# Attention scores of two heads in one pass over the TensorE array, on 64 rows each

## The chip, the core and the metric

The kernel runs on one core of a Trainium2 chip. A core has a matrix engine (TensorE, PE in the rows; its weight loads are shown apart as PEld), VectorE (DVE), ScalarE (ACT), GpSimd (POOL), and a queue, SyncE (SP), that starts transfers. The engines run their own instruction lists in order and meet at semaphores. The metric is the device time of one execution, in microseconds (us); less is better.

## What is computed

For each of 16 images of 512 channels by 1024 positions: group norm, a product with the qkv weights, attention with 8 heads of 64 channels, a projection, and the residual.

```python
xn = ((xg - mean) * rsqrt(var + EPS)).reshape(b, c, s)
xn = xn * norm_g[None, :, None] + norm_b[None, :, None]
qkv = einsum('oc,bcs->bos', qkv_w, xn) + qkv_b[None, :, None]
q, k, v = split(qkv, 3, axis=1)          # each (b, 8 heads, 64, 1024)
w = einsum('bhct,bhcs->bhts', q * scale, k * scale)
w = softmax(w, axis=-1)
a = einsum('bhts,bhcs->bhct', w, v).reshape(b, c, s)
h = einsum('oc,bcs->bos', proj_w, a) + proj_b[None, :, None]
return xf + h
```

## The kernel before

All float32 operands of the large products are split into two float16 numbers, hi and lo, and a product is the sum hi·hi + lo·hi + hi·lo; so a dense product of 128x128x512 is three matmuls of 512 columns.

Work is cut into steps. A step `t` of 64 in a batch (one image) handles one tile of attention: 128 queries of one head against all 1024 keys. Even tiles are of the first, odd tiles of the second head of a pair of heads; 16 steps are a pair. What an engine does in a step is written out by hand in its `batch` function; a loop runs it over the images, with the first and the last image peeled off. The names in the rows are these.

- **Scores** (`score_tile`, L319): four matmuls of 512 columns into `scores`, a PSUM tensor with room for two tiles. Their operands are stacked: `q_st` holds q_hi of a head on 64 rows and q_lo on the other 64, `k_st` holds k_hi (or k_lo) twice, so one matmul of all 128 rows makes two of the products, and four make the tile, lo·lo included. TensorE makes them two steps ahead, after it has waited (`probs_ready`) for ScalarE to be done with the tile that the buffer held.
- **Maximum** (`max_tile`, L584): VectorE takes the negated row maximum of tile t + 2.
- **Exponential** (`exp_tile`, L469): ScalarE writes `probs` (two buffers) and the row sums.
- **Turning** (L359): TensorE transposes `probs` of tile t, 8 blocks of 128 columns, in float32, into the two banks of `turned`. Each bank waits for `pT_lo` of the tile before.
- **Copies**: ScalarE writes each bank as float16 (`turned_hi`, L480), then VectorE writes the remainder (`turned_lo`, L591).
- **Attention** (`attend`, L331): for one block of 128 keys, 6 matmuls of 512 columns, the two heads on 64 columns of the array each, on `pT` of the half before. A step has one block; when a dense chunk stands on the even step of a pair of steps, that step has none and the odd one has two.
- **Dense chunks** (L260): the products with the weights, 12 matmuls of 512 columns (48 of 128 for v), into the one bank `dense`. `dense_schedule` says on which steps they stand. In a batch these are 28 of the 32 even steps (all but 44, 50, 54 and 60) and the odd steps 17, 21, 23 and 29; two tiny ones for the norm stand on 25 and 31. In the first batch those of the projection are left out, in the last those on steps 46 to 62.
- Each dense result of q and k goes through `qkv32` to `q_nat` and `k_nat` (VectorE hi, L637; GpSimd lo, L747), with channels of two heads on 128 rows. From there SyncE stacks them with eight transfers per pair of heads (`stack_q`, `stack_k`) into `q_st` and `k_st`.
- On steps with t mod 8 = 3 TensorE also turns the reciprocals of the row sums (L340).

On TensorE a step is: wait `probs_ready` of tile t, scores of tile t + 2, turning of tile t, dense chunk, attention. On ScalarE: copies of tile t, exponential of tile t + 2, then the drain of the dense chunk (L452, L438). On VectorE: maximum of tile t + 2, copies of tile t, then casts and statistics.

Of the kernel before, what the change touches and what calls it, by code (L numbers as in the profile page):

```python
# [56 lines left out]
def attention_block(nc, x, norm_g, norm_b, qkv_wT, qkv_b, proj_wT, proj_b, out):  # L75
# [32 lines left out]
    with ExitStack() as ctx:  # L108
        def sb(name, shape, dt=F32):
            return ctx.enter_context(nc.sbuf_tensor(name, shape, dt))  # L110
# [13 lines left out]
        q_nat = sb("q_nat", [P, 2, S], F16)  # L124
        k_nat = sb("k_nat", [P, 2, S], F16)
        q_st = sb("q_st", [P, 2, 2, S], F16)
        k_st = sb("k_st", [P, 2, 2, 2, S], F16)
# [68 lines left out]
        q_stacked = sem("q_stacked")  # L196
        k_stacked = sem("k_stacked")
# [58 lines left out]
        def _(pe):  # L256
# [57 lines left out]
            def score_tile(t):  # L314

                buf, head, q0 = t // NT % 2, t % 2, t % NT // 2 * P
                for bank in range(2):
                    for part in range(2):
                        last = nc.tensor.matmul(scores[:, t % 2, bank * HALF:(bank + 1) * HALF],  # L319
                                                q_st[:, buf, head, q0:q0 + P],  # L320
                                                k_st[:, buf, head, part, bank * HALF:(bank + 1) * HALF],
                                                start=part == 0, stop=part == 1)
                last.then_inc(scores_ready, 1)
# [18 lines left out]
            def batch(b, first, final):  # L342
                for t in range(TB):

                    pe.wait_ge(probs_ready, TB * b + t + 1)
                    if not (final and t + 2 >= TB):
                        if (t + 2) % NT == 0:
                            pair = (t + 2) // NT
                            pe.wait_ge(q_stacked, 64 * CT * b + 64 * (pair + 1))
                            pe.wait_ge(k_stacked, 64 * CT * b + 64 * (pair + 1))  # L350
                        score_tile(t + 2)
# [52 lines left out]
            pe.wait_ge(q_stacked, 64)  # L404
            pe.wait_ge(k_stacked, 64)
            score_tile(0)
            score_tile(1)
# [18 lines left out]
        def _(act):  # L426
# [61 lines left out]
            def batch(b, first, final):  # L488
                for t in range(TB):
                    if t % 8 == 4 and not (first and t < 8):  # L490
                        keep_rows(b, t // 8 - 1)
                    for bank in range(2):
                        turned_hi(b, t, bank)
                    if not (final and t + 2 >= TB):
                        exp_tile(b, t + 2)
# [35 lines left out]
            exp_tile(0, 1)  # L531
# [8 lines left out]
        def _(dve):  # L540
# [80 lines left out]
            def qkv_split_hi(b, chunk):  # L621
                _, kind, pair, part = chunk
                n = QKV.index((kind, part))
                dve.wait_ge(qkv_full, 24 * b + 6 * pair + n + 1)
                if kind == "v":

                    if begun(count := HB * b + 2 * pair - 2):
                        dve.wait_ge(att_done, count)
                    full = qkv32[:, n % 2, :].rearrange("p (s c) -> p s c", c=P)
                    hi = v_sb[:, pair % 2, 4 * part:4 * part + 4, 0, :]  # L630
                else:

                    nat, stacked = (q_nat, q_stacked) if kind == "q" else (k_nat, k_stacked)
                    if begun(count := 64 * CT * b + 64 * pair):
                        dve.wait_ge(stacked, count)
                    full, hi = qkv32[:, n % 2, :], nat[:, 0, part * HALF:(part + 1) * HALF]
                nc.vector.tensor_copy(hi, full).then_inc(qkv_hi, 1)  # L637
# [17 lines left out]
            def batch(b, first, final):  # L655
                for t in range(TB):
# [9 lines left out]
                    if not (final and t + 2 >= TB):  # L666
                        max_tile(b, t + 2)
                    if aggregate:
                        gn_aggregate(c)
                    for bank in range(2):  # L670
                        turned_lo(b, t, bank)
# [63 lines left out]
        def _(pool):  # L735
            def qkv_split_lo(b, chunk):
# [6 lines left out]
                else:  # L743
                    nat = q_nat if kind == "q" else k_nat
                    full = qkv32[:, n % 2, :]
                    hi, lo = (nat[:, i, part * HALF:(part + 1) * HALF] for i in range(2))
# [71 lines left out]
        def _(sp):  # L818
# [18 lines left out]
            def stack_q(b, pair):  # L837

                buf, h = pair % 2, HD
                sp.wait_ge(qkv_lo, 24 * b + 6 * pair + 3)
                for dst, head, src, part in ((0, 0, 0, 0), (h, 0, 0, 1), (0, 1, h, 1), (h, 1, h, 0)):
                    sp.dma_start(q_st[dst:dst + h, buf, head, :], q_nat[src:src + h, part, :]).then_inc(q_stacked, 16)

            def stack_k(b, pair):

                buf, h = pair % 2, HD
                sp.wait_ge(qkv_lo, 24 * b + 6 * pair + 4)  # L850
                for head in range(2):
                    for dst in (0, h):
                        sp.dma_start(k_st[dst:dst + h, buf, head, :, :], k_nat[head * h:(head + 1) * h, :, :])\
                            .then_inc(k_stacked, 16)

# [38 lines left out]
            def batch(b, first, final):  # L894
                for t in range(TB):
                    if t % 8 == 4 and not (first and t < 8):
                        spread_rows(b, t // 8 - 1)
                    for i, chunk in dense_of(first, final):
                        at, kind, pair, part = chunk
                        if at + 2 == t and kind in "qk" and part == 1:  # L900
                            (stack_q if kind == "q" else stack_k)(b, pair)
# [20 lines left out]
            stack_q(-1, 4)  # L922
            stack_k(-1, 4)
            sp.dma_start(w_proj_in, proj_wT.rearrange("(c p) o -> p c o", p=P)).then_inc(w_proj_loaded, 16)
            in_loop(sp, batch)
# [39 lines left out]
```

## Time and profile before

| | us |
|---|---|
| median of 3 runs | 3999.23 (3998.1 to 4000.97) |
| span of the profiled execution | 4000.2 |
| TensorE busy in it | 3940.3 |
| VectorE busy | 2989.0 |
| ScalarE busy | 2676.7 |
| GpSimd busy | 930.8 |

The span runs from the first to the last instruction. A timeline row gives the start of a group of like instructions, its length, the engine, line, and what is written from what; "idle before" in brackets tells how long the engine had nothing to do and what released it. Matmuls overlap in the array, so the length of a group on TensorE is a little more than its share of the time: the distance between the starts of two groups is what the first one costs.

### The profile page before, as it was taken

How to read it: one execution, taken by the hardware profiler on the slowest of the kernel's cores; microseconds unless marked ns; L12 is line 12 of the kernel's file. 1: busy time of each engine (PE TensorE's matmuls, PEld its weight loads, DVE VectorE, ACT ScalarE, POOL GpSimd, SP SyncE). 2: the span in 40 equal slices, each digit the busy share in tenths (PEclk: the TensorE clock that was granted, in tenths of full speed). 3: DMA queues.
4: the chain of work that ended last, by engine and by line, in shares of the span. 5: the costliest groups of instructions: out<-in, count | busy, mean ns of one | idle time of the engine just before them, and what ended most of it. 6: DMA issues, size and time to landing. Idle time of an engine off the chain costs nothing.

```text
span 4000.2 us, 84567 instructions
## 1 busy us (share of the span) xinstructions
PE 3940.3 (99%) x29376; PEld 2408.7 (60%) x29376; DVE 2989.0 (75%) x4423; ACT 2676.7 (67%) x4873; POOL 930.8 (23%) x794
## 2 busy tenths in 40 slices
PE   7999999999999999999999999999999999999999
PEld 4666666566666665665656656566565665666655
DVE  7887877768777687776877768777687776877766
ACT  5676766767667676676766767666676666767665
POOL 2122212222122221222222222221222212223121
PEclk9999999999999999999999999999999999999999
DMA  4223122231222322222222222222222222231222
GB/s 121 53 56 93 51 83 74 61 88 53 81 76 61 92 51 78 80 63 83 63 75 72 68 77 65 75 70 70 75 65 84 61 79 69 62 91 54 56 65 64
DMA packets 193880, 285.69 MB, mean 71 GB/s; under 512 B 22400, under 2 KB 92032, under 8 KB 193408
## 3 DMA queue, kind: packets, MB, share of 16 engines
q1 hardware_dynamic: 193408, 279.54, 25.1%
q8 instruction: 278, 4.55, 0.5%
q14 instruction: 194, 1.59, 0.1%
HBM read 136.33 MB, written 34.08 MB: 43 GB/s over the span
## 4 chain that ended last, share of the span: by engine, by line
PE 97%; ACT 1%; issue 1%; DVE 1%; DMA 0%; POOL 0%; SPq 0%; POOLq 0%; ACTq 0%; DVEq 0%
PE dense L260 33%; PE scores L319 23%; PE turned L359 22%; PE att_acc L331 18%; PE dense L340 1%; PE scores L260 1%; ACT probs L469 0%; DVE neg_max L584 0%; ACT pT L480 0%; DVE pT L591 0%; POOL xn L752 0%; DVE stats L551 0%; DMA k_st<-k_nat 0%; PE dense L281 0%; DMA pT<-x 0%
## 5 line engine op out<-in xcount | busy, mean ns | idle before, releaser
L584 DVE TENSOR_REDUCE neg_max<-scores 128x1 f32<-128x1024 f32 x1024 | 1251.8, 1222 | 880.6 <-PE scores L319 873.3
L480 ACT ACTIVATE pT<-turned 128x512 f16<-128x512 f32 x2048 | 1112.1, 594 | 790.2 <-PE turned L359 788.1
L591 DVE TENSOR_TENSOR pT<-turned,pT 128x512 f16<-128x512 f32 x2048 | 1307.1, 680 | 2.9 <-ACT pT L480 2.9
L469 ACT ACTIVATE probs<-scores,neg_max 128x1024 f32<-128x1024 f32 x1024 | 1145.2, 1118 | 78.6 <-DVE neg_max L584 75.4
L319 PE MATMUL scores<-k_st,q_st 128*128 128x512 f16 x4096 | 1058.2, 381 | 31.4 <-issue 24.2
L359 PEld LDWEIGHTS turned<-ident,probs 128*128 128x128 f32 x8192 | 958.1, 141 | 206.3 <-DVE pT L591 9.7
L359 PE MATMUL turned<-ident,probs 128*128 128x128 f32 x8192 | 1065.7, 273 | 2.5 <-DVE pT L591 2.5
L331 PE MATMUL att_acc<-pT,v_sb 128*64 128x512 f16 x6144 | 774.2, 384 | 0.0
L260 PE MATMUL dense<-xn,w_qkv 128*128 128x512 f16 x3048 | 699.6, 379 | 0.0
L319 PEld LDWEIGHTS scores<-k_st,q_st 128*128 128x128 f16 x4096 | 358.7, 98 | 537.9 <-issue 219.8
L260 PEld LDWEIGHTS dense<-xn,w_qkv 128*128 128x128 f16 x3048 | 298.5, 98 | 303.5 <-issue 1.0
L331 PEld LDWEIGHTS att_acc<-pT,v_sb 128*64 128x64 f16 x6144 | 298.0, 109 | 304.1 <-issue 108.0
L747 POOL TENSOR_TENSOR q_nat<-qkv,q_nat 128x512 f16<-128x512 f32 x128 | 153.5, 1199 | 976.4 <-DVE q_nat L637 976.4
L260 PE MATMUL dense<-w_qkv,xn 128*128 128x128 f16 x6096 | 361.1, 219 | 0.0
L260 PEld LDWEIGHTS dense<-w_qkv,xn 128*128 128x128 f16 x6096 | 351.0, 98 | 1.4
L260 PE MATMUL dense<-att,w_proj 128*128 128x512 f16 x1488 | 341.4, 379 | 0.0
L747 POOL TENSOR_TENSOR v_sb<-qkv,v_sb 128x512 f16<-128x512 f32 x128 | 155.5, 1215 | 790.6 <-DVE v_sb L637 790.6
L747 POOL TENSOR_TENSOR k_nat<-qkv,k_nat 128x512 f16<-128x512 f32 x128 | 152.1, 1188 | 787.5 <-DVE k_nat L637 787.5
L765 POOL TENSOR_TENSOR out_sb<-out_sb,resid 128x512 f32<-128x512 f32 x128 | 162.4, 1269 | 335.8 <-ACT out_sb L438 334.2
L260 PEld LDWEIGHTS dense<-att,w_proj 128*128 128x128 f16 x1488 | 145.6, 98 | 148.6
L469 ACT ACTIVATION_READ_ACCUMULATOR probs<-scores,neg_max 128x1 f32 x1024 | 214.7, 210 | 0.0
L438 ACT ACTIVATE out_sb<-dense,projb_sb 128x512 f32<-128x512 f32 x124 | 85.3, 688 | 112.5 <-PE dense L260 112.5
(63 smaller groups left out, 1425.7 us busy)
## 6 DMA issues: line engine op xcount, KB each, us to landing
k_st<-k_nat SPq DMA_DIRECT2D x256, 256.0 KB, 4.0
x_in<-x SPq DMA_DIRECT2D x240, 256.0 KB, 2.9
q_st<-q_nat SPq DMA_DIRECT2D x256, 128.0 KB, 2.3
recip_rows<-recip_dram SPq DMA_DIRECT2D x256, 128.0 KB, 3.0
resid<-x SPq DMA_DIRECT2D x128, 256.0 KB, 3.0
out<-out_sb SPq DMA_DIRECT2D x128, 256.0 KB, 2.0
att<-att_first SPq DMA_DIRECT2D x16, 512.0 KB, 3.7
pT<-qkv_wT SPq DMA_DIRECT2D x3, 768.0 KB, 8.9
```

Of the source, the lines that this page charges most:

```text
L260: last = nc.tensor.matmul(dst, w(i), r(k), start=n == 0 and j == 0, stop=n == count - 1 and j == 2)
L319: last = nc.tensor.matmul(scores[:, t % 2, bank * HALF:(bank + 1) * HALF], q_st[:, buf, head, q0:q0 + P], k_st[:, buf, head, part, bank * ...
L331: last = nc.tensor.matmul(att_acc[head * HD:(head + 1) * HD, :], v_sb[:, buf, s, i, head * HD:(head + 1) * HD], pT[:, half % 2, k, s, head ...
L340: nc.tensor.transpose(dense[0:8, 0:P], recip[:, :], ident[:, :]).then_inc(rows_turned, 1)
L359: last = nc.tensor.transpose(turned[:, bank, s * P:(s + 1) * P], probs[:, t % 2, k0:k0 + P], ident[:, :])
L438: nc.scalar.activation(out_sb[:, part % 2, :], bank[:, :], ACT.Identity, bias=projb_sb[:, o:o + 1], scale=QKV_SCALE)\
L469: nc.scalar.activation(probs[:, t % 2, :], scores[:, t % 2, :], ACT.Exp, bias=neg_max[:, t % 4:t % 4 + 1], accum_out=row_sum[:, t // 8 % 2 ...
L480: nc.scalar.activation(pT[:, t // 8 % 2, 0, 4 * bank:4 * bank + 4, t % 2, q0:q0 + P], turned[:, bank, :].rearrange("p (s q) -> p s q", q=P ...
L584: nc.vector.tensor_reduce(neg_max[:, t % 4:t % 4 + 1], scores[:, t % 2, :], AX.X, ALU.max, negate=True).then_inc(max_ready, 1)
L591: nc.vector.tensor_tensor(part[1], turned[:, bank, :].rearrange("p (s q) -> p s q", q=P), part[0], ALU.subtract).then_inc(pT_lo, 1)
L747: nc.gpsimd.tensor_tensor(lo, full, hi, ALU.subtract).then_inc(qkv_lo, 1)
L765: nc.gpsimd.tensor_tensor(out_sb[:, part % 2, :], out_sb[:, part % 2, :], resid[:, part % 2, :], ALU.add)\
```

## The change

The stacked copies and their transfers go. `q_nat` and `k_nat` get two buffers, one for each parity of the pair of heads. `score_pair` makes the tiles of both heads for the same queries at once: for each bank of keys three products (hi·hi, lo·hi, hi·lo), each as one matmul on rows 0 to 63 of the array for the first head and one on rows 64 to 127 for the second, 12 matmuls of 512 columns for two tiles. The two heads write different banks. It is called on odd steps only, for tiles t + 1 and t + 2, so both buffers of `scores` must be free.

ScalarE and VectorE follow: on an odd step VectorE takes the maximum of tile t + 1, makes the copies of tile t, and takes the maximum of tile t + 2. ScalarE makes the exponential of tile t + 1 at the end of odd step t, and that of tile t + 1 at the head of even step t. The wait for stacked operands turns into one for the GpSimd split of k, and SyncE's one wait for the first statistics stands ahead of its loop.

```diff
-            def score_tile(t):
-                buf, head, q0 = t // NT % 2, t % 2, t % NT // 2 * P
+            def score_pair(t):
+                buf, q0 = t // NT % 2, t % NT // 2 * P
                 for bank in range(2):
-                    for part in range(2):
-                        last = nc.tensor.matmul(scores[:, t % 2, bank * HALF:(bank + 1) * HALF],
-                                                q_st[:, buf, head, q0:q0 + P],
-                                                k_st[:, buf, head, part, bank * HALF:(bank + 1) * HALF],
-                                                start=part == 0, stop=part == 1)
-                last.then_inc(scores_ready, 1)
+                    for j, (i, k) in enumerate(((0, 0), (1, 0), (0, 1))):
+                        for head in range(2):
+                            rows = slice(head * HD, (head + 1) * HD)
+                            last = nc.tensor.matmul(scores[:, head, bank * HALF:(bank + 1) * HALF],
+                                                    q_nat[rows, buf, i, q0:q0 + P],
+                                                    k_nat[rows, buf, k, bank * HALF:(bank + 1) * HALF],
+                                                    start=j == 0, stop=j == 2)
+                            if bank == 1 and j == 2:
+                                last.then_inc(scores_ready, 1)
...
                     pe.wait_ge(probs_ready, TB * b + t + 1)
-                    if not (final and t + 2 >= TB):
-                        if (t + 2) % NT == 0:
-                            pair = (t + 2) // NT
-                            pe.wait_ge(q_stacked, 64 * CT * b + 64 * (pair + 1))
-                            pe.wait_ge(k_stacked, 64 * CT * b + 64 * (pair + 1))
-                        score_tile(t + 2)
+                    if t % 2 == 1 and not (final and t + 1 >= TB):
+                        if (t + 1) % NT == 0:
+                            pe.wait_ge(qkv_lo, 24 * b + 6 * ((t + 1) // NT) + 4)
+                        score_pair(t + 1)
...
+                    if t % 2 == 0:
+                        exp_tile(b, t + 1)
                     for bank in range(2):
                         turned_hi(b, t, bank)
-                    if not (final and t + 2 >= TB):
-                        exp_tile(b, t + 2)
+                    if t % 2 == 1 and not (final and t + 1 >= TB):
+                        exp_tile(b, t + 1)
...
-                    if not (final and t + 2 >= TB):
-                        max_tile(b, t + 2)
+                    more = t % 2 == 1 and not (final and t + 1 >= TB)
+                    if more:
+                        max_tile(b, t + 1)
+                    for bank in range(2):
+                        turned_lo(b, t, bank)
                     if aggregate:
                         gn_aggregate(c)
-                    for bank in range(2):
-                        turned_lo(b, t, bank)
+                    if more:
+                        max_tile(b, t + 2)
```

TensorE in steps 19 to 21 of the first batch, before; `turned` is the turning, `dense` a dense chunk, `att_acc` the attention:

```order
L319 MATMUL scores<-k_st,q_st 128x512 x4
L359 MATMUL turned<-ident,probs 128x128 x8
L331 MATMUL att_acc<-pT,v_sb 64x512 x12
L340 MATMUL dense<-ident,recip 8x128
L319 MATMUL scores<-k_st,q_st 128x512 x4
L359 MATMUL turned<-ident,probs 128x128 x8
L260 MATMUL dense<-xn,w_qkv 128x512 x12
L319 MATMUL scores<-k_st,q_st 128x512 x4
L359 MATMUL turned<-ident,probs 128x128 x8
L331 MATMUL att_acc<-pT,v_sb 64x512 x12
```

The same steps after:

```order
L301 MATMUL scores<-k_nat,q_nat 128x512 x12
L341 MATMUL turned<-ident,probs 128x128 x8
L314 MATMUL att_acc<-pT,v_sb 64x512 x12
L323 MATMUL dense<-ident,recip 8x128
L341 MATMUL turned<-ident,probs 128x128 x8
L239 MATMUL dense<-xn,w_qkv 128x512 x12
L301 MATMUL scores<-k_nat,q_nat 128x512 x12
L341 MATMUL turned<-ident,probs 128x128 x8
L314 MATMUL att_acc<-pT,v_sb 64x512 x12
```

The scores have left the even steps; between the scores of a pair and the turning of its first tile stand one turning and the attention of the odd step.

ScalarE in steps 23 and 24 of the first batch, before; `probs` is an exponential, `pT` the copies, `qkv32` the drain of a dense chunk:

```order
L480 ACTIVATE pT<-turned 128x4x128 x2
L469 ACTIVATE probs,row_sum<-scores,neg_max 128x1024
L480 ACTIVATE pT<-turned 128x4x128 x2
L469 ACTIVATE probs,row_sum<-scores,neg_max 128x1024
L452 ACTIVATE qkv32<-dense 128x512
```

After:

```order
L460 ACTIVATE pT<-turned 128x4x128 x2
L449 ACTIVATE probs,row_sum<-scores,neg_max 128x1024 x2
L460 ACTIVATE pT<-turned 128x4x128 x2
L432 ACTIVATE qkv32<-dense 128x512
```

The two exponentials of a pair now stand together, the second ahead of the copies of the even step.

## Rows read from the trace of the kernel before

**Rows 1.** The page, busy time of each engine: TensorE

```profile
PE 3940.3 (99%) x29376; PEld 2408.7 (60%) x29376; DVE 2989.0 (75%) x4423; ACT 2676.7 (67%) x4873; POOL 930.8 (23%) x794
```

**Rows 2.** The page, chain that ended last, shares by line

```profile
PE dense L260 33%; PE scores L319 23%; PE turned L359 22%; PE att_acc L331 18%; PE dense L340 1%; PE scores L260 1%; ACT probs L469 0%; DVE neg_max L584 0%; ACT pT L480 0%; DVE pT L591 0%; POOL xn L752 0%; DVE stats L551 0%; DMA k_st<-k_nat 0%; PE dense L281 0%; DMA pT<-x 0%
```

**Rows 3.** The page, costliest groups: busy and mean ns, idle time before

```profile
L319 PE MATMUL scores<-k_st,q_st 128*128 128x512 f16 x4096 | 1058.2, 381 | 31.4 <-issue 24.2
```

**Rows 4.** Timeline of TensorE, two steps with a dense chunk: start, length

```profile
2029.76 1.04 PE L319 MATMUL scores<-k_st,q_st 128*128 128x512 f16 x4
2030.64 1.04 PE L359 MATMUL turned<-ident,probs 128*128 128x128 f32 x8
2031.51 2.75 PE L260 MATMUL dense<-xn,w_qkv 128*128 128x512 f16 x12
2034.10 1.03 PE L319 MATMUL scores<-k_st,q_st 128*128 128x512 f16 x4
2034.96 1.04 PE L359 MATMUL turned<-ident,probs 128*128 128x128 f32 x8
2035.93 1.49 PE L331 MATMUL att_acc<-pT,v_sb 128*64 128x512 f16 x12
2037.35 1.04 PE L319 MATMUL scores<-k_st,q_st 128*128 128x512 f16 x4
```

**Rows 5.** Timeline of TensorE, steps 50 to 52, without and with a dense chunk

```profile
2206.01 1.04 PE L319 MATMUL scores<-k_st,q_st 128*128 128x512 f16 x4
...
2207.85 0.84 PE L331 MATMUL att_acc<-pT,v_sb 128*64 128x512 f16 x6
2208.62 1.04 PE L319 MATMUL scores<-k_st,q_st 128*128 128x512 f16 x4
...
2211.34 1.03 PE L319 MATMUL scores<-k_st,q_st 128*128 128x512 f16 x4
...
2215.67 1.03 PE L319 MATMUL scores<-k_st,q_st 128*128 128x512 f16 x4
```

**Rows 6.** Timeline of all engines, one odd step: turning, maximum, copies, exponential

```profile
2282.39 1.04 PE L359 MATMUL turned<-ident,probs 128*128 128x128 f32 x8
2282.59 1.23 DVE L584 TENSOR_REDUCE neg_max<-scores 128x1 f32<-128x1024 f32 x1 [1.91 <-PE scores L319]
2283.03 1.08 ACT L480 ACTIVATE pT<-turned 128x512 f16<-128x512 f32 x2 [0.53 <-PE turned L359]
...
2283.73 1.28 DVE L591 TENSOR_TENSOR pT<-turned,pT 128x512 f16<-128x512 f32 x2
2284.00 1.12 ACT L469 ACTIVATE probs<-scores,neg_max 128x1024 f32<-128x1024 f32 x1
```

**Rows 7.** Timeline, start of the program: first scores, first exponential, first steps

```profile
46.09 3.57 PE L319 MATMUL scores<-k_st,q_st 128*128 128x512 f16 x8 [6.37 <-DMA k_st<-k_nat]
...
48.00 1.23 DVE L584 TENSOR_REDUCE neg_max<-scores 128x1 f32<-128x1024 f32 x1 [7.18 <-PE scores L319]
...
49.26 1.11 ACT L469 ACTIVATE probs<-scores,neg_max 128x1024 f32<-128x1024 f32 x1 [8.90 <-DVE neg_max L584]
...
50.27 0.19 ACT L469 ACTIVATION_READ_ACCUMULATOR probs<-scores,neg_max 128x1 f32 x1
50.51 0.13 PEld L319 LDWEIGHTS scores<-k_st,q_st 128*128 128x128 f16 x2 [1.75 <-ACT probs L469]
...
56.54 1.03 PE L319 MATMUL scores<-k_st,q_st 128*128 128x512 f16 x4
...
63.16 1.03 PE L319 MATMUL scores<-k_st,q_st 128*128 128x512 f16 x4
```

**Rows 8.** Timeline, end of the program: a turning after a wait, then attention

```profile
3963.71 1.16 PE L359 MATMUL turned<-ident,probs 128*128 128x128 f32 x8 [0.36 <-DVE pT L591]
...
3964.80 0.84 PE L331 MATMUL att_acc<-pT,v_sb 128*64 128x512 f16 x6
```

**Rows 9.** Timeline, first scores of the next batch, after the loop's branch

```profile
2254.34 1.03 PE L319 MATMUL scores<-k_st,q_st 128*128 128x512 f16 x4 [1.88 <-issue]
```

More of the change, by code:

```diff
@@ L123, in attention_block @@
         qkv32 = sb("qkv32", [P, 2, HALF])
[L124 to L127, printed above, removed]
+        q_nat = sb("q_nat", [P, 2, 2, S], F16)
+        k_nat = sb("k_nat", [P, 2, 2, S], F16)
         v_sb = sb("v_sb", [P, 2, ST, 2, P], F16)
@@ L195, in attention_block @@
         qkv_lo = sem("qkv_lo")
-        q_stacked = sem("q_stacked")
-        k_stacked = sem("k_stacked")
         scores_ready = sem("scores_ready")
@@ L403, in _ @@
             wait_bank_left(-1, BEFORE[-2])
[L404 to L407, printed above, removed]
+            pe.wait_ge(qkv_lo, 4)
+            score_pair(0)
             in_loop(pe, batch)
@@ L530, in _ @@
             exp_tile(0, 0)
-            exp_tile(0, 1)
             in_loop(act, batch)
@@ L631, in qkv_split_hi @@
                 else:
[L633 to L636, printed above, removed]
+                    nat = q_nat if kind == "q" else k_nat
+                    if begun(count := TB * b + NT * (pair - 1)):
+                        dve.wait_ge(scores_ready, count)
+                    full, hi = qkv32[:, n % 2, :], nat[:, pair % 2, 0, part * HALF:(part + 1) * HALF]
                 nc.vector.tensor_copy(hi, full).then_inc(qkv_hi, 1)
@@ L745, in qkv_split_lo @@
                     full = qkv32[:, n % 2, :]
-                    hi, lo = (nat[:, i, part * HALF:(part + 1) * HALF] for i in range(2))
+                    hi, lo = (nat[:, pair % 2, i, part * HALF:(part + 1) * HALF] for i in range(2))
                 nc.gpsimd.tensor_tensor(lo, full, hi, ALU.subtract).then_inc(qkv_lo, 1)
@@ L835, in load_x @@
                     .then_inc(x_loaded[buf], 16)
[L837 to L854, printed above, removed]
             def load_residual(b, part):
@@ L899, in batch @@
                         at, kind, pair, part = chunk
-                        if at + 2 == t and kind in "qk" and part == 1:
-                            (stack_q if kind == "q" else stack_k)(b, pair)
                         if at + 1 == t and kind == "p":
@@ L921, in _ @@
                 sp.dma_start(w_qkv_in[:, :, W_PARTS[n]], by_tile[:, :, W_PARTS[n]]).then_inc(w_loaded[n], 16)
-            stack_q(-1, 4)
-            stack_k(-1, 4)
             sp.dma_start(w_proj_in, proj_wT.rearrange("(c p) o -> p c o", p=P)).then_inc(w_proj_loaded, 16)
+            sp.wait_ge(gn_done, 3 * CT)
             in_loop(sp, batch)
```

## The prediction

> **What bounds the kernel now.** I read the busy times first: TensorE is busy for 3940 of 4000.2 us [rows 1], and it makes nearly the whole of the chain that ended last, the scores 23% of it [rows 2]. Then I asked whether it waits for the softmax: the idle time ahead of all 4096 score matmuls is 31 us, most of it under "issue", at the loop's branch [rows 3]. So the kernel is a row of TensorE's work without gaps, and VectorE and ScalarE are followers with slack: the exponential of tile t is made two steps before TensorE wants it.
>
> The prices of TensorE's pieces are distances between starts [rows 4]: scores of a tile 0.86 (four matmuls, 0.216 each), turning 0.87, a dense chunk 2.59 (2.68 for v), turning ahead of attention 0.97, attention with two blocks 1.42. With one block attention costs 0.77 [rows 5]; six more matmuls cost 0.65, so 0.108 each: the two heads on 64 columns each already run side by side, two matmuls in 0.216. What is left over, 0.12 behind attention and 0.10 ahead of it, is paid at each entry to and exit from the split array. A pair of steps with one dense chunk costs 7.59 [rows 4], a step with one attention block and no dense chunk 2.61 (2206.01 to 2208.62, [rows 5]).
>
> **What the change saves on TensorE.** No row shows matmuls on 64 rows. The floor for twelve is 12 x 0.108 = 1.30, as the split columns run; the ceiling is 12 x 0.216 = 2.59, if the halves take turns. I take 1.30, since the row nearest to it is the attention, and the heads write different banks. Against 1.73 for two tiles that saves 0.43. The array is split again on the way in (0.10) and joined on the way out (0.12), if that costs what it costs around attention; bounds zero and 0.22, taken 0.21. That leaves 0.22 a pair of steps, or 512 x 0.22 = 113 us, if TensorE never waits.
>
> The rows show 0.10 us more ahead of the attention and 0.12 behind it [rows 4, 5]. The Trainium skill, page "TensorEngine Tiling (Array Packing)", section "Key Properties", says that changing the tiling mode drains TensorE; the trace agrees for columns. By that rule the change pays twice more a pair of steps, as taken here; without it the sum below would be 4120.
>
> **What it puts on the path.** Before, tile t + 2 was scored in step t and turned in step t + 2. Now the first tile of a pair, t + 1, is scored in odd step t and turned at the head of the next. In between TensorE has one turning and the attention, and the engines have to make a whole softmax. Take zero as the end of the even step's dense chunk. The engines' latencies: end of a piece on TensorE to the maximum 0.20 (2282.39, where the scores end, to 2282.59) and the start of the turning to the first copy 0.64 [rows 6]; the copies' end to the exponential -0.11 (2283.03 + 1.08 to 2284.00) [rows 6]; the maximum's end to the exponential 0.03 (48.00 + 1.23 to 49.26), the exponential with the read of its sum 1.20 (49.26 to 50.27 + 0.19), and from there to TensorE 0.05 [rows 7].
>
> TensorE: split 0.11, scores to 1.41, join, turning of t 1.51 to 2.38, split, attention 2.48 to 3.78. VectorE: maximum of t + 1 from 1.61 to 2.83. ScalarE: the copies of t stand ahead of the exponential: 1.51 + 0.64 = 2.15 to 3.23. Exponential from the later of 2.86 and 3.12: 3.12 to 4.32, TensorE told at 4.38. So it idles for 0.60 from 3.78. A turning that follows a wait also costs 0.12 more, since its weights were not loaded ahead (3963.71 to 3964.80 is 1.09, against 0.97 [rows 8, 4]), and starts 0.03 late: turning 4.41 to 5.40, dense chunk to 7.99. **7.99 against 7.59, +0.40 us.** Tile t + 2 is no trouble here: VectorE copies (1.28) to 4.14, maximum to 5.36, exponential 5.39 to 6.59; it is wanted at 7.99. That the maximum leads the copies on VectorE makes no difference to this path beyond what is written: ScalarE's copies end it.
>
> The 32 pairs of an odd and the following even step, in a batch:
>
> - 19 as above: 19 x 0.40 = 7.6.
> - 1 at the loop's branch, whose 1.88 of idle time [rows 9] covers the wait: -0.2.
> - 4 with a dense chunk on the odd step too (17, 21, 23, 29): its 2.59 hides the softmax. 4 x -0.22 = -0.9.
> - 4 whose even step has no dense chunk (44, 50, 54, 60). TensorE is through with turning and one block at 6.1, but scores only when both buffers are free, after the second exponential at 6.66. Before: 0.86 + 0.97 + 1.42 + 2.61 = 5.86. 4 x 0.80 = 3.2.
> - 4 that follow those, with one block in the odd step. They start at a wait, so scores 0 to 1.30; VectorE is at the late copies of the tile before until 1.8, maximum to 3.0, ScalarE's copies 2.04 to 3.12, exponential 3.05 to 4.25, turning from 4.33 to 5.32, dense chunk to 7.91. Before 2.61 + 4.33 (2211.34 to 2215.67) = 6.94 [rows 5]. 4 x 0.97 = 3.9.
> - The 8 turnings of reciprocals (0.11: 2.72 against 2.61 [rows 5]) now lie in waits: -0.9.
>
> That is 12.7 a batch, 203 us in 16. **The ends.** The stacking transfers go. In the loop they cost nothing, TensorE doesn't wait for them; at the start it did for 6.4 us [rows 7]. Scores can start at 39.6 instead of 46.1 and at full clock, which I make 9 us in all until the scores at 56.54. The first batch has four pairs of steps without attention, 6.62 each before (56.54 to 63.16 [rows 7]), 7.99 after: 3.4 beyond the 0.40 counted; and no projection chunks, about +6. The last batch has no dense chunk from step 44 on, nine pairs at 5.22 before (two of 2.61) and 6.9 after (two exponentials and two maxima with VectorE's copies between, 2 x 1.22 + 1.28, and 2 x 1.2 in line): 15 in place of the 7 counted. Ends together +8. SyncE's queue only gets shorter; its one new wait is for something long done.
>
> Sum: 4000.2 + 203 + 8 = 4211 as a span; the median of the runs is 1 below the profiled span, so **4210**.
>
> **Bounds.** Splits and joins free and no price for turning after a wait: the pair costs 7.64, +0.05, and the sum is 4075. Splitting rows twice as dear as columns, on the path of the 27 waiting pairs: 27 x 16 x 0.2 = 86, so 4300.
>
> **Rivals.** *The halves take turns*: scores 2.59. The pair with one chunk ends at 9.28, +1.69; the classes give 32, +1.1, 4, 8, 9 and -0.9, so 54 a batch and 4870. For it: no row shows split rows, and each head now writes all 128 PSUM partitions. Against: the split columns. 0.07.
>
> *Side by side in part*: scores 1.69, so 0.39 more on 28 pairs a batch: 4210 + 175 = 4385. For it: two outputs of 128 partitions at once, which attention hasn't; against, the exact 2 to 1 of [rows 4, 5]. 0.05. The page "TensorE: Matmul & The Clock Gate" of the Trainium skill, section "Measured speedup vs the span model", gives 3.07 for four tiles of rows; that share of the ideal for two makes the 1.69, which is an estimate.
>
> *The softmax keeps up* (the other side): TensorE would be bound by its own list, each pair 0.22 shorter: 4000 - 113 - 9 = 3878. It decides where the path from the end of the scores to TensorE's release (4.38 - 1.41 = 2.97) fits under turning and attention (2.37); break-even for a pair lies at some 2.55. For it: VectorE and ScalarE have a quarter and a third of the span idle, and an exponential started on part of the row would do it. Against: maximum 1.22, exponential 1.20 and their hand-overs stand in line in [rows 6, 7]. 0.06.
>
> *The gain of the shorter scores and the waits cancel*: it takes the low prices and 0.15 less in the path, 0.02.
>
> **How the numbers follow.** Forecast 0.80: 4210, own range 4075 to 4300. To hold 8 in 10 the range takes in the partial overlap: 4070 to 4390. A measurement tells 0.2%, 8 us. Faster 0.06, same 0.02, slower 0.92.
>
> **What would show it.** Right: the twelve score matmuls from start to start of the turning in 1.3 to 1.5 us; TensorE idle ahead of the turning, released by the exponential, near 0.6 us in most pairs and some 300 us in all; idle ahead of the scores in four pairs a batch; pairs of 7.99; the score transfers gone and the first scores near 39.6. VectorE and ScalarE as busy as before, with longer gaps. Wrong: no idle time ahead of the turning, or scores of 2.6 us a pair.

## The result and the profile after

The changed kernel takes 4290.33 us (median of 4, 4284.99 to 4291.56), the one before 3998.66 us beside it: a ratio of 1.0724, 95% interval 1.0708 to 1.0739. It is slower, by 292 us. The prediction said 4210, range 4070 to 4390.

The page of the changed kernel, busy times and the chain that ended last; they answer to [rows 1, 2]:

```profile
PE 3945.4 (92%) x31424; PEld 2254.9 (53%) x31424; DVE 3029.6 (71%) x4423; ACT 2668.1 (62%) x4873; POOL 927.5 (22%) x794
PE 69%; ACT 15%; issue 11%; DVE 5%; ACTq 0%; DVEq 0%; POOL 0%; DMA 0%; POOLq 0%
```

TensorE is as busy as before, in a span 288 us longer, and a third of the chain now runs over other engines or over nothing ("issue"). By its shorter list it should have been busy for 113 us less; most of that is taken up by the turnings, dearer behind a wait (1128.0 us on the page, 1065.7 before), and by dense chunks at a lower clock (`dense<-xn,w_qkv` 727.0 against 699.6), of which more below. The page's groups of the turning and the scores say who is waited for; [rows 3] is the scores' line of before:

```profile
L341 PE MATMUL turned<-ident,probs 128*128 128x128 f32 x8192 | 1128.0, 281 | 294.0 <-ACT probs L449 237.6
L301 PE MATMUL scores<-k_nat,q_nat 64*128 64x512 f16 x6144 | 752.2, 378 | 14.8 <-ACT probs L449 14.8
```

294 us of idle time lie ahead of the turning, 238 of them released by the exponential; nearly all of the rest, 55 us, is "issue" at the loop's branch. Now one pair of steps of the timeline, all engines, transfers and weight loads left out; it answers to [rows 4, 6]:

```profile
2307.14 1.47 PE L301 MATMUL scores<-k_nat,q_nat 64*128 64x512 f16 x12
...
2308.55 1.09 PE L341 MATMUL turned<-ident,probs 128*128 128x128 f32 x8
2308.65 1.23 DVE L565 TENSOR_REDUCE neg_max<-scores 128x1 f32<-128x1024 f32 x1 [1.33 <-PE scores L301]
2309.24 1.08 ACT L460 ACTIVATE pT<-turned 128x512 f16<-128x512 f32 x2 [1.22 <-PE turned L341]
...
2309.57 1.49 PE L314 MATMUL att_acc<-pT,v_sb 128*64 128x512 f16 x12
...
2310.21 1.12 ACT L449 ACTIVATE probs<-scores,neg_max 128x1024 f32<-128x1024 f32 x1
...
2311.55 1.09 PE L341 MATMUL turned<-ident,probs 128*128 128x128 f32 x8 [0.49 <-ACT probs L449]
...
2312.47 2.75 PE L239 MATMUL dense<-xn,w_qkv 128*128 128x512 f16 x12
...
2315.16 1.47 PE L301 MATMUL scores<-k_nat,q_nat 64*128 64x512 f16 x12
```

From scores to scores it is 8.02 us (2307.14 to 2315.16), where the same pair of steps took 7.59 before. The scores cost 1.41 up to the turning, the way out of the split array included. The exponential starts 0.11 before the copies' end (2309.24 + 1.08 = 2310.32), not behind the maximum, which was done at 2309.88. TensorE's attention is through by 2311.06, and the turning starts at 2311.55.

The classes of pairs in the loop, medians over its images, by the distances between starts of the scores. A chunk of v adds 0.09; of these lines only step 25's has one:

| pair of steps | before | forecast | after |
|---|---|---|---|
| one chunk, on the even step (typical) | 7.59 | 7.99 | 8.01 |
| the same, with the small norm product on step 25 | 7.80 | 7.99 | 8.72 |
| two chunks | 10.17 | 9.95 | 10.04 |
| even step without a chunk | 5.86 | 6.66 | 6.44 |
| the one after it | 6.95 | 7.91 | 8.01 |
| across the loop's branch | 9.53 | 9.33 | 14.61 |

Four lines are within 0.25 us of the forecast. The pair of step 25 is 0.73 over it, once an image, and the last line is a miss of 5.3 us, 13 times. TensorE's timeline across the branch, after:

```profile
2407.77 1.49 PE L314 MATMUL att_acc<-pT,v_sb 128*64 128x512 f16 x12
2410.86 0.43 PE L341 MATMUL turned<-ident,probs 128*128 128x128 f32 x2 [1.60 <-issue]
2413.82 1.44 PE L341 MATMUL turned<-ident,probs 128*128 128x128 f32 x6 [2.53 <-issue]
2415.05 5.06 PE L239 MATMUL dense<-xn,w_qkv 128*128 128x512 f16 x12
2420.04 1.47 PE L301 MATMUL scores<-k_nat,q_nat 64*128 64x512 f16 x12
```

Before there was one gap of 1.88 there [rows 9]. Now there are two, the second between the second and third matmul of a turning, with no semaphore to explain it, and the chunk behind them takes 5.06 instead of 2.75 us. Over the 13 passes the second gap is 2.24 to 2.81 us and the chunk 3.49 to 5.11. The windows of the same kernel (length, busy times, then the granted clock after POOL, DMA share, GB/s) show why it is slow:

```profile
2405.30:2410.30 5.00, 3.96 (x35) 1.95 (x32) 3.65 (x5) 2.78 (x5) 0.00 (x0) 1.00 0.03 8
2410.30:2415.00 4.70, 1.61 (x8) 1.48 (x9) 1.21 (x3) 1.68 (x3) 1.16 (x1) 0.77 0.02 7
2415.00:2420.00 5.00, 5.00 (x14) 1.67 (x11) 1.89 (x4) 0.72 (x2) 0.00 (x0) 0.53 0.01 3
2420.00:2428.00 8.00, 7.51 (x53) 3.96 (x52) 5.96 (x9) 5.04 (x9) 2.06 (x2) 1.00 0.03 8
```

In the second stretch, which has the end of the first gap and all of the second, TensorE is busy for 1.61 of 4.70 us, and the granted clock falls within it (0.77 on average). In the third it is 0.53 of full speed: its lower level (1.2 GHz) for nearly all of the chunk.

At the start of the program the first scores stand at 39.74, as forecast, and those behind the first turning and chunk at 49.06 instead of 56.54 [rows 7]: 7.5 us gained where I had made it 9.

### The profile page after: what moved, and what is told of

It is laid out like the page before. It is cut to its first block, busy times and chain, and to the rows that moved or that the text cites. A ratio compares the mean times of both kernels' runs of the same rounds, so it can differ in the third digit from the quotient of the medians.

```text
span 4287.9 us, 88041 instructions
## 1 busy us (share of the span) xinstructions
PE 3945.4 (92%) x31424; PEld 2254.9 (53%) x31424; DVE 3029.6 (71%) x4423; ACT 2668.1 (62%) x4873; POOL 927.5 (22%) x794
## 4 chain that ended last, share of the span: by engine, by line
PE 69%; ACT 15%; issue 11%; DVE 5%; ACTq 0%; DVEq 0%; POOL 0%; DMA 0%; POOLq 0%
PE dense L239 31%; PE turned L341 18%; PE scores L301 16%; ACT probs L449 11%; ACT pT L460 4%; DVE neg_max L565 3%; PE att_acc L314 2%; DVE pT L572 1%; PE scores L239 0%; ACTq L444 0%; DVE v_sb L619 0%; POOL xn L737 0%; DVE att_first L600 0%; DVE stats L532 0%; DMA pT<-x 0%
## 5 line engine op out<-in xcount | busy, mean ns | idle before, releaser
L341 PE MATMUL turned<-ident,probs 128*128 128x128 f32 x8192 | 1128.0, 281 | 294.0 <-ACT probs L449 237.6
L341 PEld LDWEIGHTS turned<-ident,probs 128*128 128x128 f32 x8192 | 882.9, 141 | 715.8 <-DVE pT L572 376.3
L301 PE MATMUL scores<-k_nat,q_nat 64*128 64x512 f16 x6144 | 752.2, 378 | 14.8 <-ACT probs L449 14.8
L239 PE MATMUL dense<-xn,w_qkv 128*128 128x512 f16 x3048 | 727.0, 390 | 0.0
L301 PEld LDWEIGHTS scores<-k_nat,q_nat 64*128 64x128 f16 x6144 | 257.8, 94 | 438.6 <-issue 133.2
L432 ACT ACTIVATE qkv<-dense,qb_scaled 128x512 f32<-128x512 f32 x126 | 86.6, 687 | 145.9 <-PE dense L239 145.9
```

The source lines that it names most:

```text
L239: last = nc.tensor.matmul(dst, w(i), r(k), start=n == 0 and j == 0, stop=n == count - 1 and j == 2)
L301: last = nc.tensor.matmul(scores[:, head, bank * HALF:(bank + 1) * HALF], q_nat[rows, buf, i, q0:q0 + P], k_nat[rows, buf, k, bank * HALF: ...
L341: last = nc.tensor.transpose(turned[:, bank, s * P:(s + 1) * P], probs[:, t % 2, k0:k0 + P], ident[:, :])
L432: nc.scalar.activation(qkv32[:, n % 2, :], bank[:, :], ACT.Identity, bias=bias, scale=scale)\
```

## The experiments

Two questions: is it the softmax between a pair's scores and its first turning that costs 211 of the 292 us, as forecast, and what are the other 80?

**1. The loop's body placed elsewhere.** TensorE's loop alone, everything else as in the changed kernel. An option of the loop puts the first instruction of its body at a given slot of a block of 256 instructions.

```diff
-            with engine.Fori(1, B - 1) as b:
+            with nc.Fori(1, B - 1, engines=..., head_slot={PE: 0}) as b:
```

> The changed kernel, with TensorE's loop body placed so that its first instruction stands at slot 0 of a block of 256 instructions; nothing else differs. In the changed kernel's trace the loop's branch costs TensorE a first gap of 1.6 us, then two transposes, a second gap of 2.3 to 2.8 us that no semaphore explains, and a dense chunk of 5.06 instead of 2.75 us: a pair of steps of 14.6 us, 13 times. Theory (the supply of instructions runs out again a few instructions into the body, because of where the body starts): the second gap and the slow chunk go, the pair falls to about 9.4 us, total 4290 - 13 x 5.1 = about 4225 us. Rival (the second gap is a wait for data or for the softmax, or belongs to any branch into a pair that is waited for): within 10 us of 4290.

4223.22 us (4222.59 to 4232.62), ratio to before 1.0562 (1.0545 to 1.058). TensorE's timeline across the branch:

```profile
1851.03 1.49 PE L315 MATMUL att_acc<-pT,v_sb 128*64 128x512 f16 x12
1854.23 1.09 PE L342 MATMUL turned<-ident,probs 128*128 128x128 f32 x8 [1.72 <-issue]
1855.16 2.75 PE L240 MATMUL dense<-xn,w_qkv 128*128 128x512 f16 x12
1857.85 1.47 PE L302 MATMUL scores<-k_nat,q_nat 64*128 64x512 f16 x12
```

The second gap is gone, and with it, in twelve of the thirteen passes, the slow chunk. The pair takes 9.13 us, and 67 us come back without any change to the work or its order: so much of the 80 us is an accident of where the body happened to lie. The order's own cost is 4223 - 4000 = 223, where the forecast had 211. In the one other pass a single gap is followed by a slower turning and chunk all the same:

```profile
2115.27 1.56 PE L342 MATMUL turned<-ident,probs 128*128 128x128 f32 x8 [1.96 <-issue]
2116.62 4.01 PE L240 MATMUL dense<-xn,w_qkv 128*128 128x512 f16 x12
```

**2. The same thing done to the kernel before.** `head_slot={PE: 232}` in the kernel before.

> The kernel before, with TensorE's loop body placed to start at slot 232 of a block of 256 instructions. Theory (the place of the body makes the second gap): the kernel before gets a second gap of some 2.5 us within the first few dozen instructions of each pass, perhaps with a slow chunk behind it: 13 x 2.5 to 13 x 5.1, so 4030 to 4065 us. Rival (the second gap comes from the new order of work): 3999 us as before.

4017.39 us, ratio 1.0042 (1.0028 to 1.0056): slower by 17 us, by a gap in the middle of a turning that wasn't there:

```profile
1018.33 1.03 PE L320 MATMUL scores<-k_st,q_st 128*128 128x512 f16 x4 [1.65 <-issue]
1019.20 0.93 PE L360 MATMUL turned<-ident,probs 128*128 128x128 f32 x7
1021.04 0.33 PE L360 MATMUL turned<-ident,probs 128*128 128x128 f32 x1 [0.91 <-issue]
1021.26 2.76 PE L261 MATMUL dense<-xn,w_qkv 128*128 128x512 f16 x12
```

So the place of the body makes a second gap in either kernel; both experiments write the loop by the same call, so it isn't the call. The size was over-estimated: the gap is 0.74 to 1.31 us, and the chunk stays at 2.76 in eleven of the thirteen passes. In the other two it takes 5.08 and 5.12.

**3. The dense chunks behind the scores.** If TensorE waits because it lacks work between scores and turning, give it some: the chunks move to the odd steps, the attention to the even ones.

```diff
-    steps = {1: [0, 2, 4, 6, 8, 10], 2: [16, 18, 20, 22, 24, 26], 3: [32, 34, ...
+    steps = {1: [1, 3, 5, 7, 9, 11], 2: [17, 19, 21, 23, 25, 27], 3: [33, 35, ...
...
-                        if t // 2 * 2 in dense_steps:
-                            blocks = [s - 1, s] if t % 2 else []
+                        if t // 2 * 2 + 1 in dense_steps:
+                            blocks = [] if t % 2 else [s, s + 1]
```

> The changed kernel with the dense chunks on odd steps, behind the scores of a pair and the turning, and the two attention blocks on the even step; the turning of the reciprocals one step earlier; the same work in all. Theory (the wait for the softmax of the pair's first tile is what costs, and 2.6 us of dense work between its scores and its turning hides it): a pair of steps with one chunk is TensorE's own list, 1.40 + 0.87 + 2.59 + 0.97 + 1.42 = 7.25 us instead of 8.01, idle time ahead of the turning nearly gone; with pairs of 10.0 where both steps have a chunk, total about 3870 to 3960 us, the upper end if a second gap at the loop's branch stays. Rival (splitting the rows or VectorE's load is the bound): above 4200 us.

4143.72 us, ratio 1.0359 (1.0341 to 1.0376): better than the changed kernel by 147, but far from the 3870 to 3960 expected. A pair with a chunk, TensorE alone:

```profile
2312.33 1.47 PE L301 MATMUL scores<-k_nat,q_nat 64*128 64x512 f16 x12
2313.73 1.09 PE L341 MATMUL turned<-ident,probs 128*128 128x128 f32 x8
2314.66 2.84 PE L239 MATMUL dense<-w_qkv,xn 128*128 128x128 f16 x48
2317.34 1.04 PE L341 MATMUL turned<-ident,probs 128*128 128x128 f32 x8
2318.31 1.49 PE L314 MATMUL att_acc<-pT,v_sb 128*64 128x512 f16 x12
2319.73 1.47 PE L301 MATMUL scores<-k_nat,q_nat 64*128 64x512 f16 x12
```

No idle time ahead of the second turning: 7.40 with a chunk of v, 7.30 with the others, against 7.68 and 7.59 before. So where a chunk hides the softmax, the shorter scores pay, 0.28 a pair. Over the whole program 96 of the 238 us that the turnings waited for the exponential are left. Other pairs missed the forecast: of those whose odd step has no chunk two take 7.02 and one 7.66, two in which the attention waits for VectorE's scaling 8.1 each, two near the norm's small products 8.59 and 8.45, and the one across the branch 12.75.

**4. The pairing alone.** The kernel before with its stacked operands and four full matmuls a tile, but two tiles scored together on odd steps.

```diff
-                    if not (final and t + 2 >= TB):
...
-                        score_tile(t + 2)
+                    if t % 2 == 1 and not (final and t + 1 >= TB):
...
+                        score_tile(t + 1)
+                        score_tile(t + 2)
```

> The kernel before with its stacked operands, transfers and four full-array matmuls a tile, but two tiles scored together on odd steps, in the changed kernel's order on all engines: the pairing alone, without split rows. Theory (the order puts the softmax on the path; the split rows save): scores 1.73, turning from 1.73, copies 2.37 to 3.45, exponential to 4.54, turning to 5.6, chunk to 8.2: pairs of 8.2 us against 8.01, total 4350 to 4380 us, less the loop's second gap (up to 65) if it isn't there. Rival (the split rows cost the time, the pairing is harmless): about 4000 us.

4377.55 us in a single run: slower than the changed kernel, as expected if the order costs and the split rows save. The scores of two tiles take 1.73 here, 1.41 there, and the typical pair 8.19 (8.2 worked out). This kernel has two gaps at the branch too (1.55 to 2.00, then 1.80 to 2.35), so the comparison is with 4290: the pairing, its gaps included, costs 377 us against the kernel before, and the split rows give 87 of them back.

**5. No maximum.** The reduction is left out, the exponential is taken of the plain scores. VectorE has 1.22 us a tile less.

```diff
-                nc.vector.tensor_reduce(neg_max[:, t % 4:t % 4 + 1], scores[:, t % 2, :], AX.X, ALU.max, ...
...
-                                     bias=neg_max[:, t % 4:t % 4 + 1],
+                                     bias=0.0,
```

> The changed kernel without the row maximum (left out, so the exponential is taken of the plain scores and VectorE has 1.22 us less a tile). Theory (the path from a pair's scores to its first turning is ended by ScalarE's copies, which stand ahead of the exponential, 0.3 us after the maximum would be ready): pairs with one chunk stay at 8.01 us; only the four pairs whose even step has no dense chunk shorten, 6.44 to about 6.2; total 4260 to 4280 us. Rival (VectorE's maximum is what TensorE waits for): 0.4 to 1.2 us less in 27 pairs a batch, below 4120 us.

4213.08 us in a single run, 77 less than the changed kernel. It lies below the 4260 to 4280 expected, and above the rival's 4120. The typical pair is 7.92 instead of 8.01, and that much comes from the exponential itself, which with a constant in place of the column takes 1.03 instead of 1.12:

```profile
2308.11 1.09 ACT L460 ACTIVATE pT<-turned 128x512 f16<-128x512 f32 x2 [1.22 <-PE turned L341]
...
2309.09 1.03 ACT L449 ACTIVATE probs<-scores 128x1024 f32<-128x1024 f32 x1
```

It still starts at the copies' end. So the maximum isn't what the typical pair waits for; ScalarE's copies, which themselves wait for the turning behind the scores, are. The pairs without a chunk fell from 6.44 to 6.10, the pair after the norm from 8.72 to 8.01.

**6. VectorE's order undone.** Copies of tile t, then both maxima.

```diff
-                    if more:
-                        max_tile(b, t + 1)
                     for bank in range(2):
                         turned_lo(b, t, bank)
+                    if more:
+                        max_tile(b, t + 1)
```

> The changed kernel with VectorE's order undone: on odd steps both copies of tile t, then the maximum of tile t + 1. Theory: the maximum starts behind the copies, at 4.1 instead of 1.6 us, the exponential ends at 6.6 and the turning of the pair's first tile starts at 6.7 instead of 4.4: pairs of 10.2 instead of 8.0 us, the four with chunks on both steps 10.2, the four without one 7.8: about 5230 us. Rival (the order on VectorE doesn't matter, since it has slack): 4290 us.

5363.35 us in a single run (5230 expected). Typical pairs take 10.12, as worked out (10.2); those without a chunk 8.30 and the ones after them 11.8, more than expected. This part of the change, then, is worth 1070 us: with it the maximum is out of the way, without it the maximum is the path. The longer waits also reach the clock at times: of 254 chunks of `dense<-xn,w_qkv` 169 still take 2.75 us, the others up to 5.11. In this pair the chunk takes 3.65, behind a turning that had waited for 3.04:

```profile
2300.30 1.91 PE L341 MATMUL turned<-ident,probs 128*128 128x128 f32 x8 [3.04 <-ACT probs L449]
...
2302.00 3.65 PE L239 MATMUL dense<-xn,w_qkv 128*128 128x512 f16 x12
```

**7. The heads' matmuls apart.** For each bank three of the first head, then three of the second.

```diff
-                    for j, (i, k) in enumerate(((0, 0), (1, 0), (0, 1))):
-                        for head in range(2):
+                    for head in range(2):
+                        for j, (i, k) in enumerate(((0, 0), (1, 0), (0, 1))):
```

> The changed kernel with the same twelve score matmuls of a pair in another order: for each bank the three of the first head, then the three of the second, so that only neighbours at the seams lie on different rows. Theory (two matmuls on different rows run side by side only where they follow each other): nine slots of 0.216 instead of six, 1.94 instead of 1.30 us, pairs of 8.65, total 4560 to 4590 us. Rival A (rows never overlap more than the chip finds by itself, order is indifferent): 4290. Rival B (no overlap at the seams either): 2.6 us, total above 4850 us.

4296.86 us in a single run, the same as the changed kernel: rival A. The twelve still take 1.41 (2306.10 to 2307.51):

```profile
2306.10 1.48 PE L301 MATMUL scores<-k_nat,q_nat 64*128 64x512 f16 x12
2307.51 1.09 PE L341 MATMUL turned<-ident,probs 128*128 128x128 f32 x8
```

In the single records the matmuls start in twos, 10 ns apart and 0.216 us from two to two; with the heads alternating they start 4 ns apart. Three matmuls that have to follow each other on the first 64 rows don't hold up the ones for the other rows.

**8. The kernel before with a branch hint.**

```diff
-            with engine.Fori(1, B - 1) as b:
+            with nc.Fori(1, B - 1, engines=..., hint_back_edge=True) as b:
```

> The kernel before, with a hint at the head of each pass that the closing branch will be taken, on all engines; nothing else differs. Theory (the 1.6 to 1.9 us behind the loop's branch is the fetch of the body's first instructions, which the hint starts early): 13 x 1.8 = 23 us less, 3977 us. Rival (the gap is the branch and the register work itself): within 5 us of 4000.

3980.02 us (3979.38 to 3980.8), ratio 0.995 (0.9934 to 0.9967). 0.5% is clear of the noise. The gap at the branch fell to 0.16 to 0.27 us, and in some passes to nothing:

```profile
1995.74 1.03 PE L320 MATMUL scores<-k_st,q_st 128*128 128x512 f16 x4 [0.27 <-issue]
```

This version beats both kernels, by 20 us and by 310.

**9. The gaps of the third experiment filled.** Chunks on odd steps; where an odd step has none, it gets three attention blocks; VectorE scales a half one step earlier; the norm's small operations wait a step; all loops hinted.

```diff
-                        if t // 2 * 2 in dense_steps:
-                            blocks = [s - 1, s] if t % 2 else []
-                        else:
-                            blocks = [s]
+                        blocks = blocks_of(dense_steps, t - s)[s]
...
-                    if t % 8 == 0 and not (first and t < 16):
+                    if t % 8 == 7 and not (first and t < 15):
```

> The changed kernel with the dense chunks on odd steps as in the third experiment, and what was seen to wait there taken away: odd steps without a chunk get three attention blocks instead; VectorE scales the attention of a half one step earlier, at the head of a step whose scores are being made; the small norm operations stand one step later than the copy they follow; two chunks of the last pair of heads stand two steps earlier; all loops have the branch hint. Same work. Theory (TensorE must have at least 2.97 us of its own work between the scores of a pair and the first turning): each pair is TensorE's own list, 7.30 us with one chunk, 10.05 with two, and no pair waits for long: about 240 us a batch against 247.4, total 3880 to 3930 us, faster than both kernels. Rival (VectorE and ScalarE, at 70% and 60% busy, become the bound once TensorE is filled): above 3980 us, what the kernel before takes with the hint.

4015.55 us, ratio 1.0031 (1.0021 to 1.0042): 275 of the 292 us are back, but it doesn't reach the kernel before, let alone 3880 to 3930. Some 70 of the 275 are the hint's (experiment 10), and the kernel before takes 3980.02 with the same hint: like against like, this one is some 35 us slower. An image takes 247.4 us in the loop, as before. Pairs with a chunk reach 7.30, as expected. Not so the pair across the branch: it waits 2.69 us for the exponential and takes 7.62 in seven of the thirteen passes; in the other six the clock falls behind that wait (granted 0.50 in the last 2.5 us of one such pair), and it takes 8.49 to 9.20. Nor the pairs without a chunk, of which one in full:

```profile
2185.78 1.47 PE L302 MATMUL scores<-k_nat,q_nat 64*128 64x512 f16 x12 [0.66 <-ACT probs L461]
...
2187.79 1.22 DVE L585 TENSOR_REDUCE neg_max<-scores 128x1 f32<-128x1024 f32 x1
...
2189.04 1.11 ACT L461 ACTIVATE probs<-scores,neg_max 128x1024 f32<-128x1024 f32 x1
...
2190.12 1.22 DVE L585 TENSOR_REDUCE neg_max<-scores 128x1 f32<-128x1024 f32 x1
2190.37 1.09 PE L356 MATMUL turned<-ident,probs 128*128 128x128 f32 x8
2191.37 1.11 ACT L461 ACTIVATE probs<-scores,neg_max 128x1024 f32<-128x1024 f32 x1 [1.12 <-DVE neg_max L585]
...
2192.63 1.47 PE L302 MATMUL scores<-k_nat,q_nat 64*128 64x512 f16 x12 [0.40 <-ACT probs L461]
```

6.85 us, and it is a line: scores, maximum, VectorE's copies, maximum, exponential, next scores. Before, two such steps cost 5.22. With room for two tiles and both written at once, a pair can't be scored until the second exponential of the one before is done, however TensorE is filled. Three pairs an image are of this kind. Nor do all the others reach 7.30: nine lie at 7.30 to 7.40, twelve at 7.5 to 7.75, where a turning of reciprocals (0.2), a chunk of v (0.1) or a short wait is added; four with two chunks are at 9.98 to 10.05 against 10.17, and three at 7.03 to 7.12. With the pair across the branch it is the 247.4 of before. So the rival's number holds (above 3980) and its reason in part: not the load of VectorE and ScalarE is the bound, but their line behind one pair of buffers.

**10. The third experiment with the hint.**

> The third experiment's kernel with the branch hint on all engines, nothing else. Theory: the two gaps at the branch (2.3 and 2.5 us) and the slow chunk behind go: 13 times about 5, so 4144 - 65 = about 4080 us; what is left above 4000 lies in the pairs without a chunk on the odd step and in those where attention waits for VectorE's scaling, which the kernel run beside it fills. Rival (the branch has nothing to do with it): 4144.

4074.66 us in a single run, 69 below the third; the pair across the branch 7.62 instead of 12.75. The steps from there to 4015.55 are those of the ninth.

**11. Whole heads apart.** Six matmuls of the first head, then six of the second.

> The changed kernel with the score matmuls of a pair as six of the first head, both banks, and then six of the second. With three and three, the traces showed the heads' matmuls starting 10 ns apart all the same. Theory A (a matmul for rows that are free overtakes those that wait for theirs, however many): scores still 1.30 and total within 10 us of 4290. Theory B (it overtakes only a few): between 1.5 and 2.6 us for the scores, each 0.1 more costing 27 x 16 x 0.1 = 43 us, so up to 4850.

4510.74 us in a single run: theory B. Scores up to the turning take 1.84 us:

```profile
2307.73 1.92 PE L301 MATMUL scores<-k_nat,q_nat 64*128 64x512 f16 x12
2309.57 1.09 PE L341 MATMUL turned<-ident,probs 128*128 128x128 f32 x8
```

Less the 0.11 of the way out that is 1.73, eight slots of 0.216: in the single records two matmuls start alone, then four times two, then two alone. The pairs grew by 0.45, and the time by 220.

## Why the prediction was right, and where it was not

- **TensorE isn't waited for but waits.** Right. 238 us of idle time ahead of the turning are released by the exponential, 0.49 in the typical pair (some 300 and 0.6 forecast). That the sum under the turning is 294 is luck: 55 of it is the branch's.
- **Split rows at 0.108 a matmul.** Right, from the nearest row, the attention's split columns: 1.41 up to the turning with the way out, forecast 1.30 + 0.10. The rivals on partial overlap and on taking turns fall by that row; experiment 11 shows what such an overlap would have cost.
- **Splits and joins, 0.21 a pair.** Right: the chunk ahead of the scores takes 2.69 (2312.47 to 2315.16) instead of 2.59, and the way out is in the 1.41. The Trainium skill, page "TensorEngine Tiling (Array Packing)", section "Key Properties", says that a change of the tiling mode drains TensorE; the trace agrees for rows (0.10 us on the way in, 0.11 on the way out) as well as for columns, in so far as the time is paid.
- **The path: copies, then exponential, then turning.** Right, the sum to 0.03 us (7.99 forecast, 8.01 or 8.02 measured) and the steps in it to about 0.1, and experiments 5 and 6 show that its end is ScalarE's copies with the order as changed, and the maximum without. Experiment 3 shows the wait go where there is work to cover it.
- **The classes.** Sizes a little off: pairs without a chunk 6.44 and not 6.66 (the second maximum began about 0.1 us earlier than in my line, and the exponential with it; the other 0.1 is the way into the split array, which I had counted ahead of these scores too), the ones after them 8.01 and not 7.91. One pair was missed. Step 25's small norm product is written to the one bank `dense`, VectorE reads it out only behind a maximum and two casts, and the next chunk waits for the bank:

```profile
2262.06 0.15 DVE L542 COPY g_mean<-dense 128x4 f32<-128x4 f32 x1
...
2262.27 2.85 PE L239 MATMUL dense<-w_qkv,xn 128*128 128x128 f16 x48 [0.45 <-DVE g_mean L542]
```

With a chunk of v that is 8.72 us instead of 7.99, 0.7 an image, 11 us.
- **The pair at the loop's branch, "whose 1.88 of idle time covers the wait: -0.2".** Wrong: this is the step that failed. It costs 5.1 more and not 0.2 less, 13 x 5.3 = 69 us, nearly all of the 80 between 4210 and 4290. In its place the runs showed a second gap of 2.2 to 2.8 us a few instructions into the body and a chunk at the lower clock behind it. With the body placed elsewhere the gap goes, and the slow chunk in all passes but one (experiment 1, -67 us); there the pair takes 9.13 against 9.33 forecast, so that the first gap does cover the wait. I had carried the gap of the kernel before over as if the body's place had nothing to do with it.
- **The ends, +8.** Right as a sum. By the starts of the scores the start gained 7.5 us (9 forecast), the first image takes 20.8 more (22 forecast) and the last, to the end of the program, 19.0 more (21 forecast): 32.3 together against 33.4. What is left of the 223 measured against 211 lies in the loop: its fourteen images take 3651.0 us in experiment 1 and 3461.8 before, 189 more where 14 x 12.7 = 178 were forecast, and step 25's pair is 10 of the 11.
- **The rival on the other side** (3878, if the softmax keeps up) had the right condition, work of 2.97 us between scores and turning. Experiments 3 and 9 met it in most pairs and didn't get there, since it says nothing of the second exponential, which the next pair's scores wait for.

What stays open: which instruction the second gap falls on, and why it was 2.5 us in one kernel and 1 in the other, was seen and not explained. Nor is it known why the same wait lowers the clock in some passes and not in others. Whether room for three tiles of scores would let the split rows pay wasn't tried.

## What to carry to other kernels

Two pieces of work made at once need both of their buffers free at once: a change that saves on the busiest engine by batching should be priced by the line from the batch's first result to its first use, and against the work that stands between them on that engine. The shares of busy time said a quarter and a third of slack on the followers; the line of hand-overs had none. And a loop's branch is part of the schedule: look at the first pass's instructions for gaps that no semaphore explains before a time of a few parts in a hundred is put down to the change.

## What the runs showed of the hardware that was not expected

- The place of a loop's first instruction changes the time: 67 us of 4290 in one kernel, 17 us of 4000 in the other, by a gap in each of 13 passes (2.24 to 2.81 us in the one, 0.74 to 1.31 in the other) and the chunks at the lower clock behind some of them. A branch hint takes nearly all of the first gap (1.8 to 0.2 us), and with it the third experiment's kernel has no second gap either.
- Matmuls for one half of the rows start beside those for the other even if three of the same half stand ahead of them in the program (1.41 us for twelve either way); with six ahead, only four of the six found a partner (1.84 us).
- Behind gaps of 1.60 and 2.53 us with two short matmuls between them the granted clock was at its lower level for the next chunk (0.53 over 5 us). The length of a gap alone doesn't tell: behind a single gap at the branch the chunk kept its 2.75 us in twelve passes (1.54 to 1.93 us) and took 4.01 in one (1.96), and behind the same wait of 2.69 us in experiment 9 the clock fell in six passes of thirteen.
- An exponential of 1024 columns takes 1.03 us with a constant bias and 1.12 with one from a column.
